# Second attention in head pairs: scores in neighbouring banks, vector steps of 1024 columns, one bank for all turns

**Trace summary.** The page is one execution under the profiler, slowest core; times in us unless marked ns, Lnnn a source line. Parts: engine busy times, 40 slices in busy tenths (PEclk is TensorE's granted clock), DMA queues, the critical chain, the costliest instruction groups (busy, mean ns, idle before and its releaser), DMA issues.

```text
span 728.8 us, 14939 instructions
## 1 busy us (share of the span) xinstructions
PE 632.7 (87%) x5086; PEld 406.0 (56%) x5091; DVE 499.9 (69%) x1159; ACT 465.0 (64%) x980; POOL 348.3 (48%) x578
## 2 busy tenths in 40 slices
PE   4789889888988899666789999899898799999996
PEld 2444444444444354565556565565565566988885
DVE  3778988888888137564797888988988211754456
ACT  2168888888888655010888889889899667043320
POOL 4254676676664440175767777777778100000000
PEclk9669999999999979897689999999999889999999
DMA  8323332331331000002021021021020000000000
GB/s 322 94 49 83 104 88 54 94 94 48 94 101 41 2 1 0 1 2 54 12 51 47 14 60 44 16 59 45 16 59 1 1 0 1 9 8 16 8 9 14
DMA packets 20302, 33.08 MB, mean 45 GB/s; under 512 B 4778, under 2 KB 12371, under 8 KB 20100
## 3 DMA queue, kind: packets, MB, share of 16 engines
q1 hardware_dynamic: 20196, 32.12, 16.1%
q0 software_dynamic: 32, 0.02, 0.0%
HBM read 8.95 MB, written 1.07 MB: 14 GB/s over the span
## 4 chain that ended last, share of the span: by engine, by line
PE 52%; DVE 19%; ACT 15%; issue 9%; POOL 4%; DMA 0%; DVEq 0%; POOLq 0%; ACTq 0%; SPq 0%
PE bank L1638 9%; PE bank L1583 7%; DVE negmax L966 7%; PE bank L1304 5%; PE bank L1325 5%; PE bank L1510 4%; ACT prob L812 4%; PE bank L1351 3%; PE bank L1521 3%; PE bank L1500 2%; PE bank L1421 2%; ACT hid L869 2%; PE bank L1340 2%; DVE negmax L1136 2%; DVE clip L1129 2%
## 5 line engine op out<-in xcount | busy, mean ns | idle before, releaser
L966 DVE TENSOR_REDUCE negmax<-bank 128x2 f32<-128x512 f32 x256 | 164.4, 686 | 29.3 <-PE bank L1304 28.1
L647 POOL TENSOR_TENSOR dec<-clip,w_late 128x512 f32<-128x512 f32 x128 | 139.4, 1096 | 48.7 <-DVE clip L1129 40.1
L689 ACT ACTIVATE probs<-bank 128x512 f32<-128x512 f32 x256 | 138.7, 594 | 35.2 <-PE bank L1311 34.4
L812 ACT ACTIVATE prob<-dec,negmax 128x256 f32<-128x256 f32 x256 | 116.7, 511 | 16.5 <-DVE negmax L1136 15.4
L1129 DVE TENSOR_SCALAR clip<-bank 128x512 f32<-128x512 f32 x128 | 87.1, 680 | 30.8 <-PE bank L1500 28.8
L1510 PE MATMUL bank<-w_early,prob 128*128 128x128 f32 x512 | 86.9, 294 | 14.7 <-ACT prob L812 14.5
L869 ACT ACTIVATE hid<-bank,w_late 128x512 f32<-128x512 f32 x72 | 49.5, 688 | 67.3 <-PE bank L1583 66.2
L1325 PE MATMUL bank<-probs,v 128*32 128x256 f32 x1024 | 82.5, 394 | 7.0 <-ACT ot L695 6.8
L1136 DVE TENSOR_REDUCE negmax<-dec 128x2 f32<-128x512 f32 x128 | 86.3, 674 | 0.0
L1304 PE MATMUL bank<-stack 32*128 32x256 f32 x512 | 67.9, 341 | 17.0 <-DVE negmax L966 15.9
L1304 PEld LDWEIGHTS bank<-stack 32*128 32x128 f32 x512 | 41.6, 194 | 73.3 <-DVE negmax L966 58.1
(11 more groups left out here) (224 smaller groups left out, 917.3 us busy)
## 6 DMA issues: line engine op xcount, KB each, us to landing
stack<-hl SPq DMA_DIRECT2D x96, 128.0 KB
stack<-hl SPq DMA_DIRECT2D x128, 64.0 KB, 2.1
w_late<-in_late SPq DMA_DIRECT2D x1, 3379.0 KB, 16.1
tabs<-table_rows SPq DMA_DIRECT2D x8, 256.0 KB, 3.1
tabs<-table_rows SPq DMA_DIRECT2D x8, 128.0 KB, 3.5
out<-x_all SPq DMA_DIRECT2D x8, 128.0 KB, 1.9
w_early<-in_early SPq DMA_DIRECT2D x1, 960.0 KB, 5.2
x_all<-in_x SPq DMA_DIRECT2D x1, 896.0 KB, 7.0
```

The source lines that it names most:

```text
L647: gp.tensor_tensor(dec[:, u % 4, :], clip[:, u % 2, :], wl("decay"), ALU.mult).then_inc(c_mul, 1)
L689: nc.scalar.activation(probs[:, r % 2, j, :], ps_t[n % 3][:, :], ACT.Exp, scale=SCALE0).then_inc(s_exp, 1)
L812: ins = nc.scalar.activation(prob1[:, h % 2, t * T:(t + 1) * T], dec[:, h % 4, t * T:(t + 1) * T], ACT.Exp, bias=negmax1[:, h % 4, t:t + 1])
L966: nc.vector.tensor_reduce(negmax[:, g, w, :, j], ps_s[n % 3][:, :].rearrange("p (t k) -> p t k", t=NT), AX.X, ALU.max, negate=True).then_i ...
```

**Old kernel.**

| what | value |
|---|---|
| time, median of 3 | 733.86 us |
| the profiled execution's own time | 730.64 us |
| its span | 728.8 us |
| busy over the span: TensorE, VectorE, ScalarE, GpSimd | 632.7, 499.9, 465.0, 348.3 us |
| busy from 460 to 480 us: TensorE, VectorE, ScalarE, GpSimd | 18.13, 18.27, 17.96, 16.47 us |
| granted TensorE clock from 460 to 480 us, share of full | 1.00 |

**Reference program.**

```python
q = x @ Wq; k = x @ Wk; v = x @ Wv
latent_kv = (k + v) @ W_down_kv
k_rec = latent_kv @ W_up_k
v_rec = latent_kv @ W_up_v
qh, kh, vh = heads(q), heads(k_rec), heads(v_rec)
scores = einsum('bhqd,bhkd->bhqk', qh, kh) * scale
scores = clip(nan_to_num(scores, nan=-1e9), -CLAMP, CLAMP)
decay = exp(-LAMBDA_DECAY * TIME_STEP * abs(idx[:, None] - idx[None, :]))
scores = scores * decay[None, None, :, :]
scores = clip(nan_to_num(scores, nan=-1e9), -CLAMP, CLAMP)
attn = softmax(scores, axis=-1)
out = einsum('bhqk,bhkd->bhqd', attn, vh)
...
h = layernorm(x) * (1 + ca) + sa
x = x + ga * attention(h)
h = layernorm(x) * (1 + cb) + sb
x = x + gb * mixture_of_experts(h)
```

**Modification.** The four engines' lists for the second attention are rewritten. Scores of two heads go by one step into two neighbouring banks (four banks for scores instead of two), the two heads' matmuls interleaved. Clip, decay and maxima are one instruction each for two heads, 1024 columns; the decay result has three buffers of a pair instead of four of a head. The exponential follows the scores by 4 ticks instead of 3, the turn by 5 instead of 4, the copy by 6 instead of 4. The products with v have one bank instead of two, and all turns and projections share one bank instead of two, in one order. The output projection of a batch moves from the end of the tick list, one batch behind, to tick 1 of the next call, two batches behind; the copy of its operand moves to tick 0 of that call. The normalisation ahead of the second expert layer moves from VectorE to GpSimd.

```diff
+        psum = ctx.enter_context(nc.psum_tensor("bank", [128, 8, 512], F32))
+        banks = [psum[:, i, :] for i in range(8)]
+        ps_s1, ps_t1 = (psum[:, 0:2, :], psum[:, 2:4, :]), banks[4:6]
...
-        clip = sb("clip", [128, 2, NT * T])
-        dec = sb("dec", [128, 4, NT * T])
+        clip = sb("clip", [128, 2, 2, NT * T])
+        dec = sb("dec", [128, PAIRS, 2, NT * T])
...
         ORDER_1 = [
-            [("xT", 1, c_ht, 1, 0), ("qk", 1, c_lo, 1, 0), ("h4T", -2, c_h4, 1, 0), ("v", 1, c_vs, 1, 0),
-             ("oT", -1, c_ots, 1, 0)],
-            [("t0", -1, c_ok, 2, 0), ("t1", -1, c_ok, 2, 1), ("y", -1, c_yg, 1, 0)]]
+            [("y", -2, c_yg, 1, 0), ("t0", -1, c_ok, 2, 0), ("xT", 1, c_ht, 1, 0), ("qk", 1, c_lo, 1, 0),
+             ("h4T", -2, c_h4, 1, 0), ("t1", -1, c_ok, 2, 1), ("v", 1, c_vs, 1, 0), ("oT", -1, c_ots, 1, 0)]]
...
# GpSimd
-                    if has(b, 0):
-                        n = 16 * b + u
-                        gp.wait_ge(c_clip, n + 1)
-                        ge(gp, c_exp, n - 3)
-                        gp.tensor_tensor(dec[:, u % 4, :], clip[:, u % 2, :], wl("decay"), ALU.mult).then_inc(c_mul, 1)
+                    if has(b, 0) and u % 2 == 0:
+                        m = 8 * b + u // 2
+                        gp.wait_ge(c_clip, m + 1)
+                        ge(gp, c_exp, 2 * (m - PAIRS) + 2)
+                        gp.tensor_tensor(dec[:, m % PAIRS, :, :], clip[:, m % 2, :, :],
+                                         wl("decay").unsqueeze(1).broadcast_to([128, 2, NT * T]),
+                                         ALU.mult).then_inc(c_mul, 1)
...
-                    if u == 4 and has(b, -2):
-                        inverse_std1(1, b - 2)
+                    if u == 5 and has(b, -2):
+                        c = b - 2
+                        inverse_std1(1, c)
+                        gp.wait_ge(c_ln[1][3], c + 1)
+                        ge(gp, c_h4p, c)
+                        hold(gp)
+                        for t in range(NT):
+                            ins = gp.tensor_scalar(xn4[:, t, :], x_all[:, NT * c + t, :], meanvar1[1][:, t, 0:1],
+                                                   rstd1[1][:, t:t + 1], ALU.subtract, ALU.mult)
+                        ins.then_inc(c_ln[1][4], 1)
...
# ScalarE
-                    if u == 14 and has(b, -1):
-                        act.wait_ge(c_oT, b)
-                        ge(act, c_y, b - 1)
-                        nc.scalar.activation(o1t[:, :], ps_m[0][:, 0:T], ACT.Copy).then_inc(c_ots, 1)
+                    if u == 0 and has(b, -2):
+                        act.wait_ge(c_oT, b - 1)
+                        ge(act, c_y, b - 2)
+                        nc.scalar.activation(o1t[:, :], ps_x[:, 0:T], ACT.Copy).then_inc(c_ots, 1)
...
# VectorE
+                    if has(b, 0) and u % 2 == 0:
+                        m = 8 * b + u // 2
+                        dve.wait_ge(c_s, m + 1)
+                        ge(dve, c_mul, m - 1)
+                        nc.vector.tensor_scalar(clip[:, m % 2, :, :], ps_s1[m % 2], -CLAMP / SCALE1, CLAMP / SCALE1,
                                                 ALU.max, ALU.min).then_inc(c_clip, 1)
+                    if u % 2 == 0 and has(b, 0 if u else -1):
+                        m = 8 * b + u // 2 - 1
+                        dve.wait_ge(c_mul, m + 1)
+                        ge(dve, c_exp, 2 * (m - PAIRS) + 2)
+                        nc.vector.tensor_reduce(negmax1[:, m % PAIRS, :],
+                                                dec[:, m % PAIRS, :, :].rearrange("p i (t k) -> p (i t) k", t=NT),
                                                 AX.X, ALU.max, negate=True).then_inc(c_max, 1)
...
-                    if u == 6 and has(b, -2):
-                        ge(dve, c_h4p, b - 2)
-                        normalise1(1, b - 2, xn4)
...
# TensorE
+                m, g = 8 * b + h // 2, h // 4
+                if h % 4 == 0:
                     pe.wait_ge(c_st[g], 64 * (b + 1))
-                ge(pe, c_clip, n - 1)
+                ge(pe, c_clip, m - 1)
                 for t in range(NT):
+                    for i in range(2):
+                        rows_j = slice(32 * ((h + i) % 4), 32 * ((h + i) % 4) + 32)
+                        ins = mm(ps_s1[m % 2][:, i, t * T:(t + 1) * T], stack1[rows_j, g, 0, t * 128:(t + 1) * 128],
+                                 stack1[rows_j, g, 1, :], start=True, stop=True)
                 ins.then_inc(c_s, 1)
...
-                    for r, tick, off in ((0, 9, 0), (1, 13, 0), (2, 1, -1), (3, 5, -1)):
+                    for r, tick, off in ((0, 10, 0), (1, 14, 0), (2, 2, -1), (3, 6, -1)):
...
+                    if u == 1 and has(b, -2):
+                        wait_emptied(pe, 0, "y", b, ORDER_1)
+                        pe.wait_ge(c_ots, b - 1)
+                        for t in range(NT):
+                            ins = mm(ps_x[:, t * C:(t + 1) * C], o1t[:, t * 128:(t + 1) * 128], wl("wo"),
+                                     start=True, stop=True)
+                        ins.then_inc(c_y, 1)
```

More of the change, by code:

```diff
@@ L28 @@
 SLOTS = 5
+PAIRS = 3
 TOPK_WARM = 56
@@ L73, in sem @@
             return ctx.enter_context(nc.semaphore(name))
-        banks = [ctx.enter_context(nc.psum_tensor(f"bank{i}", [128, 512], F32)) for i in range(8)]
+        psum = ctx.enter_context(nc.psum_tensor("bank", [128, 8, 512], F32))
+        banks = [psum[:, i, :] for i in range(8)]
         ps_a, ps_b, ps_pv, ps_m = banks[0:2], banks[2:4], banks[4:6], banks[6:8]
         ps_s, ps_t, ps_o, ps_x = banks[0:3], banks[3:6], banks[6], banks[7]
+        ps_s1, ps_t1 = (psum[:, 0:2, :], psum[:, 2:4, :]), banks[4:6]
         w_early = sb("w_early", [128, N_EARLY])
@@ L257, in build @@
         xn4 = sb("xn4", [128, NT, C])
-        negmax1 = sb("negmax1", [128, 4, NT])
+        negmax1 = sb("negmax1", [128, PAIRS, 2 * NT])
         ok1 = sb("ok1", [128, 2, 2, NT, J, HS + 1])
@@ L358, in over_pairs @@
             for b in range(B - 4, B):
-                ahead(-1, [range(0, 2), range(2, 4), range(4, 6), range(6, H)][b - (B - 4)])
+                ahead(-1, [range(0, 2), range(2, 5), range(5, 7), range(7, H)][b - (B - 4)])
                 body(b, b % 2, last=(b == B - 1))
@@ L642, in body1 @@
                 for u in ticks:
-                    if has(b, 0):
-                        n = 16 * b + u
-                        gp.wait_ge(c_clip, n + 1)
-                        ge(gp, c_exp, n - 3)
-                        gp.tensor_tensor(dec[:, u % 4, :], clip[:, u % 2, :], wl("decay"), ALU.mult).then_inc(c_mul, 1)
-                    if u == 0 and has(b, 1):
+                    if has(b, 0) and u % 2 == 0:
[5 more added lines that the diff above has]
+                                         ALU.mult).then_inc(c_mul, 1)
+                    if u == 1 and has(b, 1):
                         inverse_std1(0, b + 1)
@@ L651, in body1 @@
                         spread_v1(b, 0)
-                    if u == 7 and has(b, 0):
+                    if u == 9 and has(b, 0):
                         spread_v1(b, 1)
-                    if u == 10 and has(b, -1):
+                    if u == 13 and has(b, -1):
                         c = b - 1
@@ L665, in body1 @@
                         ins.then_inc(c_o, 1)
-                    if u == 1 and has(b, -2):
+                    if u == 3 and has(b, -2):
                         c = b - 2
@@ L805, in body1 @@
                 for u in ticks:
-                    h, off = at(u, 3)
+                    h, off = at(u, 4)
                     if has(b, off):
                         n = 16 * (b + off) + h
-                        act.wait_ge(c_max, n + 1)
+                        k = n // 2 % PAIRS
+                        act.wait_ge(c_max, n // 2 + 1)
                         ge(act, c_pt, n - 1)
                         for t in range(NT):
-                            ins = nc.scalar.activation(prob1[:, h % 2, t * T:(t + 1) * T], dec[:, h % 4, t * T:(t + 1) * T],
-                                                       ACT.Exp, bias=negmax1[:, h % 4, t:t + 1])
+                            ins = nc.scalar.activation(prob1[:, h % 2, t * T:(t + 1) * T],
+                                                       dec[:, k, h % 2, t * T:(t + 1) * T], ACT.Exp,
+                                                       bias=negmax1[:, k, NT * (h % 2) + t:NT * (h % 2) + t + 1])
                         ins.then_inc(c_exp, 1)
-                    h, off = at(u, 4)
+                    h, off = at(u, 6)
                     if has(b, off):
@@ L820, in body1 @@
                             ge(act, c_pv, 4 * (b + off) + h // 4 - 1)
-                        nc.scalar.activation(probt[:, h // 4 % 2, h % 4, :], ps_b[h % 2][:, :],
+                        nc.scalar.activation(probt[:, h // 4 % 2, h % 4, :], ps_t1[h % 2][:, :],
                                              ACT.Copy).then_inc(c_ev, 1)
```

(80 more changed lines are left out.)

15 lines of the change are left out of this document (5 added, 10 removed).

**Estimate beforehand.** No engine is full; waits between engines bound a batch, with ScalarE's floor about 24.5 us. From 27.3 to 25.3 us a batch takes 14.5 us off, the end loses 5: 724 us, 713 to 735 in 8 of 10 cases.

**After the run.** The edit cost 1.9% of the run time.

The changed kernel takes 746.9 us (median of 4, 741.94 to 748.86), against 732.98 us for the kernel before (median of 4): a ratio of 1.0186, with a 95% interval from 1.0141 to 1.0231. It is slower by about 14 us. The profiled execution took 748.86 us, with a span of 747.1 us, the longest of the four.

The account below looks back on a forecast made before the run.

Parts of the forecast that it names:

- TensorE saves up to 4 us a batch through interleaved scores: Second attention: score matmuls at the first attention's 133 ns instead of 257 save TensorE up to 4 us per batch.
- 25.3 us a batch, 2.0 less than before: Steady part of the second attention: 27.3 us a batch falls to 25.3, over about 7.3 batches' worth 14.5 us off.
- the sum: Whole kernel: 14.5 us off in the second attention's steady part, 5 us lost at its end, giving 724 us.
- VectorE waits less for scores, as their banks hold four heads: Second attention: score banks hold four heads instead of two, so VectorE waits less for scores; no size given.
- One bank for eight takers: Second attention: single bank's hand-overs delay TensorE about 1 us at two places a batch, 739 us; slower by over 0.5%: 0.18.
- The normalisation, 0.6 us, moves to GpSimd: Ahead of the second expert layer: one normalisation, 0.6 us, leaves VectorE for GpSimd.
- larger pieces of work on GpSimd: Second attention: larger lumps on GpSimd stand against the savings; no size given.
- VectorE saves about 1 us a batch through wide steps: Second attention: eight clips and maxima of 1024 columns replace sixteen of 512, saving about 1 us together.
- The tail loses about 5 us: End of second attention: 5.5 us open from projection to normalised rows, less 1.7, plus 1.5 of drain; together 5 lost.
- The 1.5 us for a deeper pipeline's end: End of second attention: the deeper pipeline drains about 1.5 us later, part of the 5 us lost.

**Why the prediction was wrong.**

The forecast was 724 us, 713 to 735; the kernel took 746.9. The main cause of the measured outcome is that TensorE loses its clock. With less to do, TensorE idles once a batch ahead of the residues of q and k (VectorE has to take them out of the one shared bank before TensorE may use it again), and does the burst of work behind that wait at half its clock: 0.51 where the kernel before had 1.00. Adding twelve idle matmuls a batch (their results are not read) in that place, and undoing nothing, took the changed kernel to 732.75 us, 0.9993 of the kernel before [0.9971, 1.0015]. The wait itself, and GpSimd's work ahead of it, are the second cause. The third is the end of the second attention, where the last output projection behind the hidden layers costs about 3.6 us net; that one was forecast.

Point by point:

- **TensorE saves up to 4 us a batch through interleaved scores: right as work, wrong as gain.** The scores' busy time fell from 65.8 to 34.1 us, 4.0 us a batch. But all of TensorE's work was priced at the durations of a trace in which its clock was 1.00 in the steady part (420 to 560 us).
- **25.3 us a batch, 2.0 less than before: this step failed.** A batch took 29.3 from 420 us on, 2.1 more than before. The loss of the clock, which the sum put at nothing, accounts for 2.2 us: with idle matmuls in the wait a batch took 27.1, and the same seven pieces of TensorE's chain 3.94 instead of 6.92 us. The wait for the residues and GpSimd's longer work account for 1.5 more: with the normalisation back on VectorE, the turn for the second layer norm later, the last projection moved ahead and idle matmuls added, a batch took 25.6 us and the kernel 718.55. The shares depend on the order: those three edits without idle matmuls took a batch from 29.3 to 27.2 (727.04 us), and the idle matmuls then gave 1.6. So the forecast fitted a kernel whose TensorE keeps its clock and waits little, and the change makes neither true.
- **VectorE waits less for scores, as their banks hold four heads: wrong for the change as it stands.** Ahead of its clips it waited 36.0 us in all for scores, against 28.8 before. With idle matmuls in the wait and nothing else changed it waited 24.8 us, and with the waits relieved as well 15.5.
- **One bank for eight takers, 1 us at two places a batch, as the strongest way to the other side, 739 us: right mechanism, wrong size.** TensorE is held at one place, 2.3 us, where a turn waits for residues that VectorE takes only in the same tick; from 420 to 560 us its waits list no other taker of that bank. Moving that turn behind the next scores and turn gave 738.43 us, not the whole loss. What the wait does to the clock was left out.
- **The normalisation, 0.6 us, moves to GpSimd: mis-sized.** There it takes 1.57 us for the two blocks of a batch, just ahead of a 2 us product for which the maxima and then the residues wait; the forecast named such larger pieces of work on GpSimd and gave them no price. The normalisation left on VectorE takes 1.80 us for its two blocks instead of 1.37. With the other back on VectorE the kernel took 738.71 us, and that one 1.74 us, where it had been 0.59.
- **VectorE saves about 1 us a batch through wide steps: right, and more.** Clips and maxima fell by 18.6 us over eight batches, 2.3 us each by busy time.
- **The tail loses about 5 us: about right.** From the first hidden layer to the end it went from 153.2 to 159.2 us; with the projection put back alone it was 153.9, for 1.7 us ahead of the hidden layers. From the projection to normalised rows it took 5.9 us (608.24 to 614.10), 5.5 in the forecast. The 1.5 us for a deeper pipeline's end were not measured apart.

The Trainium skill, in "TensorE: Matmul & The Clock Gate", section "A second HAM failure mode: psum-queue depth-cycling", tells of a kernel in which TensorE idles for short times between groups of matmuls and its clock swings between the two levels, so that throughput is lost though the matmuls at full clock are as quick as ever. The trace agrees: the clock is 0.51 in one stretch of three microseconds and 1.00 in the next, each batch from 420 to 560 us has a stretch of three at 0.60 or less, and the longest wait ahead of it was 2.34 us.

The longer normalisations on VectorE fit what the Trainium skill says in "SBUF — State Buffer", section "Who interferes with whom": VectorE's `tensor_scalar` can take a mode that needs the SBUF ports it shares with GpSimd, and whichever began first keeps them for its whole instruction. Instructions of GpSimd grew from 1.10 to 2.00 us, and the longest normalisation of one block on VectorE from 1.12 to 1.81 us. No run here took GpSimd's product away to show it alone.

What stays open: the kernel with all parts relieved and kept busy gains 14 us on the kernel before, but how that divides between interleaved scores, wider steps and the deeper pipeline was not tried apart. Nor was it shown what in the waits between the engines keeps a batch of that kernel at 25.6 us, or why the three edits without idle matmuls, with no wait for the residues above 0.3 us, still lose the clock.

**What to carry to other kernels.**

When a change takes work from TensorE, ask where its idle time will lie and what it has to do right behind it: durations read from a trace at full clock hold only if it keeps that clock. Look at the granted clock in stretches of a few microseconds around each long wait, not in means over a stage (0.91 over twenty microseconds was 0.51 over three). A few idle matmuls into a free bank, placed in the wait, tell in one run whether a loss is the wait or the clock behind it.

**What the runs showed of the hardware.**

In the changed kernel the clock fell without a long pause: the longest wait was 2.34 us, with TensorE busy for 2.75 of the six microseconds from 446 to 452. Seven idle matmuls a batch (1.03 and 0.82 us) held it at 1.00 from 440 to 560 us where the waits were shorter, and took the kernel from 727.04 to 718.55 us. The half clock set in at different places: it added 1.5 us to one batch of the changed kernel and 2.98 to the one ahead of it, which lasted 28.6 and 30.1 us. The same difference of 1.5 us stands between its batches, which alternate between about 28.6 and 29.8 to 30.1 us; the pieces of the other batches were not added up.
